# Segment sums copied by another engine, biases preset in halves, node rows loaded a turn earlier

## The edit

The copy of the segment sums from `p_first` to `staged` moves from VectorE to ScalarE, between tanh of chunk c and the first-layer silu of chunk c+2; there are four `staged` buffers in place of two. Slots 0, 1 and 2 of each turn have their bias preset by VectorE, in two halves of 512 columns, one ahead of the message and one behind it; slot 3 alone still has bias matmuls. Node features are loaded and added one turn earlier. In the layer norm at the end, the square root and the reciprocal are done for two pieces at a time, and two of the warm-up matmuls at the end go (two others at the start write the second `p_second` buffer now).

```diff
+PRESETS = 3
...
-        staged = [sb(f"staged{s}", [P, 2, WINDOW]) for s in range(2)]
+        staged = [sb(f"staged{s}", [P, 2, WINDOW]) for s in range(BODY)]
...
             load_x(0, 2)
             load_x(0, 3)
+            load_nodes(0)
 
             for j in range(1, 3):
                 for s in range(SLOTS):
                     sp.wait_ge(first_done, (j - 1) * SLOTS + s + 1)
                     load_x(j, s)
-                wait(sp, x_added, j - 1)
-                load_nodes(j - 1)
+                sp.wait_ge(x_added, j)
+                load_nodes(j)
                 sp.wait_ge(rel_ready, j)
                 load_dst_t(j)
             with sp.Fori(3, CHUNKS // SLOTS - 1) as j:
                 for s in range(SLOTS):
                     sp.wait_ge(first_done, j * SLOTS + (s + 1 - SLOTS))
...
 
                 pool.wait_ge(x_t_in, b * 16 + 16)
                 pool.tensor_tensor(x_t[:, :], x_t[:, :], fours[:, :].broadcast_to([D, P]), ALU.mult).then_inc(x_scaled, 1)
                 cols = bass.ds(b * P, P)
                 pool.wait_ge(x_scaled, b + 1)
-                pool.wait_ge(sums_added, b * (2 * BODY) + 4)
+                wait(pool, sums_added, added)
                 pool.tensor_tensor(sums[0:D, cols], sums[0:D, cols], x_t[:, :], ALU.add).then_inc(x_added, 1)
 
             def add(b, s):
+
                 c = b * BODY + s
+                if isinstance(b, int) and c == 0:
+                    add_nodes(0, 0)
                 at = window_starts(c)
                 pool.wait_ge(sums_staged, c + 1)
                 for h in range(2):
-                    if s == 2 and h == 0:
+                    if s == 0 and h == 0:
                         pool.wait_ge(x_added, b + 1)
+                    if s == 2 and h == 0 and not (isinstance(b, int) and b in (0, BLOCKS - 1)):
+                        pool.wait_ge(x_added, b + 2)
                     wait(pool, sums_added, c * 2 + h)
                     pool.tensor_tensor(sums[:, bass.ds(at[h], WINDOW)], sums[:, bass.ds(at[h], WINDOW)],
-                                       staged[s % 2][:, h, :], ALU.add).then_inc(sums_added, 1)
-                if s == 1:
-                    add_nodes(b)
+                                       staged[s % BODY][:, h, :], ALU.add).then_inc(sums_added, 1)
+                if isinstance(b, int) and b == 0:
+                    if s == 3:
+                        add_nodes(1, 2 * BODY)
+                elif s == 1 and not (isinstance(b, int) and b == BLOCKS - 1):
+                    add_nodes(b + 1, b * (2 * BODY) + 4)
 
             pool.wait_ge(sums_zero, 2)
             pool.wait_ge(sums_third_zero, 1)
...
+            with pool.Fori(1, CHUNKS // BODY - 1) as j:
                 for s in range(BODY):
                     add(j, s)
+            for s in range(BODY):
+                add(BLOCKS - 1, s)
             for f in range(FINALS):
                 if not is_direct(f):
-                    pool.wait_ge(rstd_ready, f + 1)
+                    pool.wait_ge(rstd_ready, f // 2 + 1)
                     pool.wait_ge(y_copied, copies(f))
                     norm(pool, f, y[:, f * FINAL:(f + 1) * FINAL, :], normed)
 
...
@@ -384,6 +395,12 @@
                     act.wait_ge(second_done, c + 1)
                     wait(act, msg_ready, c - 1)
                     second(s, silu_ready, gate_ready)
+                if exists(c - 1):
+                    act.wait_ge(seg_done, c)
+                    if not isinstance(c, int) or c >= BODY:
+                        act.wait_ge(sums_added, c * 2 + 2 - 2 * BODY)
+                    act.activation(staged[(s - 1) % BODY][:, :, :], p_first[(s - 1) % 2][:, :, 0:WINDOW], ACT.Copy)\
+                       .then_inc(sums_staged, 1)
                 if exists(c + 2):
                     if isinstance(j, int) and c == -2:
                         act.wait_ge(b1_in, 16)
...
@@ -411,8 +428,9 @@
                     if not is_direct(f):
                         act.activation(y[:, f * FINAL:(f + 1) * FINAL, :].rearrange("p b d -> p (b d)"), folded(f), ACT.Copy)\
                            .then_inc(y_copied, 1)
-                if f:
-                    cols = slice((f - 1) * FINAL, f * FINAL)
+                if f and f % 2 == 0:
+
+                    cols = slice((f - 2) * FINAL, f * FINAL)
                     act.wait_ge(summed, f)
                     act.activation(stat[:, 1, cols], stat[:, 0, cols], ACT.Sqrt, bias=eps[:, 0:1]).then_inc(std_ready, 1)
 
...
@@ -431,10 +449,10 @@
                 dve.scalar_tensor_tensor(msg[s % 2][:, :, :], gate[s % 2][:, :, :], 1.0, silu[s % 2][:, :, :],
                                          ALU.add, ALU.mult).then_inc(msg_ready, 1)
 
-            def preset(biased):
-
-                dve.tensor_copy(p_second[0][:, :, :, :], bias_two[:, :, :].rearrange("p k (o d) -> p k o d", o=1)
-                                .broadcast_to([P, 2, 2 * TILES, D])).then_inc(biased, 1)
+            def preset(s, o, biased):
+
+                dve.tensor_copy(p_second[s % 2][:, o, :, :], bias_two[:, o, :].rearrange("p (k d) -> p k d", k=1)
+                                .broadcast_to([P, 2 * TILES, D])).then_inc(biased, 1)
 
             def gated(c, s):
                 dve.wait_ge(silu_ready, c + 1)
@@ -449,23 +467,21 @@
                     bases(slice(0, BODY))
                     dve.wait_ge(bias_two_in, 16)
                     dve.wait_ge(second_warm, 1)
-                    preset(biased)
+                    for k in range(2):
+                        for o in range(2):
+                            preset(k, o, biased)
                     dve.wait_ge(dst_t_in, 16)
                     dve.wait_ge(base_ready, 1)
                     relative(0)
                     dve.wait_ge(iota_ready, 1)
-
-                if exists(c) and s % 2 == 0:
+                if exists(c):
+                    presets = (s + 2) % BODY < PRESETS and exists(c + 2)
+                    if presets:
+                        dve.wait_ge(silu_ready, c + 1)
+                        preset(s, 0, biased)
                     gated(c, s)
-                if exists(c - 1):
-                    dve.wait_ge(seg_done, c)
-                    wait(dve, sums_added, c * 2 - 4)
-                    dve.tensor_copy(staged[(s - 1) % 2][:, :, :], p_first[(s - 1) % 2][:, :, 0:WINDOW])\
-                       .then_inc(sums_staged, 1)
-                if exists(c) and s % 2 == 1:
-                    gated(c, s)
-                if s % 2 == 0 and exists(c) and exists(c + 2):
-                    preset(biased)
+                    if presets:
+                        preset(s, 1, biased)
                 if s == 3 and exists(c + 1):
                     dve.wait_ge(dst_t_in, j * 16 + 32)
                     if isinstance(j, int) and j == 0:
@@ -474,6 +490,7 @@
                 if exists(c + 1):
                     if s == 3 or isinstance(j, int) and c == -1:
                         dve.wait_ge(rel_ready, j + 1 + (s + 1) // BODY)
+                    wait(dve, seg_done, c)
                     hot(s + 1, rel[:, bass.ds(c + 1, 1), :], onehot_ready)
                 if exists(c) and s == 0:
                     rel_extremes(j)
...
+            def inverse(n):
+                cols = slice(2 * n * FINAL, (2 * n + 2) * FINAL)
+                dve.wait_ge(std_ready, n + 1)
                 dve.reciprocal(stat[:, 2, cols], stat[:, 1, cols]).then_inc(rstd_ready, 1)
-                if is_direct(f):
-                    dve.wait_ge(rstd_ready, f + 1)
-                    norm(dve, f, folded(f).rearrange("p (b d) -> p b d", d=D), direct_normed)
+
+            def direct(f):
+                dve.wait_ge(rstd_ready, f // 2 + 1)
+                norm(dve, f, folded(f).rearrange("p (b d) -> p b d", d=D), direct_normed)
 
             for f in range(FINALS + 1):
                 if f < FINALS:
                     variance(f)
-                if f:
-                    inverse(f - 1)
+                if f and f % 2 == 0:
+                    inverse(f // 2 - 1)
+                    direct(f - 1)
 
         @block.tensor
         def _(pe):
...
-                warm = pe.matmul(p_second[0][:, o, :, :].rearrange("p t d -> p (t d)"), warm_rows[:, :],
+            for n in range(4):
+
+                warm = pe.matmul(p_second[n // 2][:, n % 2, :, :].rearrange("p t d -> p (t d)"), warm_rows[:, :],
                                  warm_rows[:, :].rearrange("p (o n) -> p o n", o=1).broadcast_to([P, TILES, P]),
                                  start=True, stop=True, skip_group_check=True)
             warm.then_inc(second_warm, 1)
-            keep_warm(6)
+            keep_warm(4)
             pe.wait_ge(w1_in, 16)
 
             def first(s, first_done):
...
                 pe.sem_inc(second_begun, 1)
-                for o in range(2 if s % 2 else 0):
+                for o in range(2 if s % BODY >= PRESETS else 0):
                     rows = slice(D * o, D * o + D)
                     for m in range(2):
```

(66 more changed lines are left out.)

## What the kernel has to compute

```python
def _gated_mlp(x, W1, b1, W2, b2, G1, g1, G2, g2):
    h = silu(x @ W1 + b1)
    h = silu(h @ W2 + b2)
    g = silu(x @ G1 + g1)
    g = sigmoid(g @ G2 + g2)
    return h * g

messages = _gated_mlp(edge_attr_64, W1, b1, W2, b2, G1, g1, G2, g2)
summed = segment_sum(messages, dst, num_segments=12500)
x = layernorm(x + (x + summed), eps=1e-5)     # no scale, no shift
```

## Baseline

| | before |
|---|---|
| median of 3 runs | 978.95 us (978.33 to 979.4) |
| the profiled execution | 980.61 us |
| its span in the profile | 978.5 us |
| TensorE (PE) busy | 962.2 us, 98% of the span |
| VectorE (DVE) busy | 838.8 us, 86% |
| ScalarE (ACT) busy | 835.1 us, 85% |
| GpSimd (POOL) busy | 369.0 us, 38% |
| chain that ended last | PE 96%, DVE 1%, POOL 1% |
| of it, by operation | second layer 38%, first layer 36%, segment sums 18%, bias matmuls 4% |
| ACT silu waiting for PE second layer | 125.2 us in 392 waits |
| granted TensorE clock, 100 to 900 us | 1.00 |

### Profiler output for the unedited kernel

One profiled execution on the slowest core, in us unless ns is written; L12 is line 12 of the kernel. 1 busy time (PEld: TensorE's weight loads), 2 busy tenths in 40 slices (PEclk: granted clock), 3 DMA queues, 4 the chain that ended last, 5 costly groups with the idle time before them and its releaser, 6 DMA issues.

```text
span 978.5 us, 99765 instructions
## 1 busy us (share of the span) xinstructions
PE 962.2 (98%) x41957; PEld 735.8 (75%) x41958; DVE 838.8 (86%) x1710; ACT 835.1 (85%) x1216; POOL 369.0 (38%) x1017
## 2 busy tenths in 40 slices
PE   7999999999999999999999999999999999999996
PEld 4777777777777777777777777777777777777775
DVE  5788888888888888888888888888888888888885
ACT  4888888888888888888888888888888888888885
POOL 7333333333333333333333333333333333333333
PEclk9999999999999999999999999999999999999998
DMA  4344444444344444444344444444444444444423
GB/s 127 102 113 113 120 115 112 114 116 118 111 113 113 118 116 113 114 115 119 112 113 112 116 118 114 113 114 119 114 113 111 116 117 116 113 113 117 116 60 135
DMA packets 81169, 111.41 MB, mean 114 GB/s; under 512 B 22529, under 2 KB 30977, under 8 KB 81154
## 3 DMA queue, kind: packets, MB, share of 16 engines
q1 hardware_dynamic: 80578, 111.03, 41.0%
q10 hardware_dynamic: 576, 0.16, 0.1%
HBM read 107.95 MB, written 3.21 MB: 114 GB/s over the span
## 4 chain that ended last, share of the span: by engine, by line
PE 96%; DVE 1%; POOL 1%; issue 1%; ACT 0%; POOLq 0%; ACTq 0%
PE p_second L625 38%; PE p_first L606 36%; PE p_first L637 18%; PE p_second L617 4%; DVE stat L563 1%; DVE y L199 0%; POOL sums L286 0%; PE p_first L584 0%; DVE stat L568 0%; PE p_second L721 0%; ACT sq L409 0%; POOL bias_rows L303 0%; POOL bias_ones L280 0%; DVE chunk_outside L515 0%; DVE most_outside L516 0%
## 5 line engine op out<-in xcount | busy, mean ns | idle before, releaser
L336 POOL TENSOR_TENSOR sums<-sums,staged 128x48 f32 x784 | 267.0, 341 | 567.1 <-DVE staged L463 500.2
L625 PE MATMUL p_second<-w2g,hidden 64*64 64x64 f32 x25088 | 452.2, 219 | 4.6 <-issue 2.6
L625 PEld LDWEIGHTS p_second<-w2g,hidden 64*64 64x64 f32 x25088 | 441.5, 135 | 12.5 <-issue 6.3
L374 ACT ACTIVATE hidden<-p_first,b1g 128x1024 f32<-128x1024 f32 x392 | 438.6, 1119 | 4.8 <-PE p_first L606 4.8
L606 PE MATMUL p_first<-x_in,w1g 64*64 64x512 f32 x3136 | 426.7, 601 | 0.4 <-issue 0.3
L637 PEld LDWEIGHTS p_first<-onehot,msg 64*64 64x64 f32 x12544 | 262.7, 134 | 212.4 <-issue 204.9
L378 ACT ACTIVATE silu<-p_second 128x512 f32<-128x512 f32 x392 | 234.1, 597 | 125.2 <-PE p_second L625 125.2
L431 DVE SCALAR_TENSOR_TENSOR msg<-gate,silu 128x512 f32<-128x512 f32 x392 | 271.2, 692 | 77.5 <-ACT gate L379 65.9
L637 PE MATMUL p_first<-onehot,msg 64*64 64x48 f32 x12544 | 260.8, 217 | 1.2 <-issue 1.0
L424 DVE TENSOR_TENSOR onehot<-iota,rel 128x384 f32<-128x384 f32 x392 | 248.3, 633 | 14.5
L436 DVE COPY p_second<-bias_two 128x1024 f32<-128x1024 f32 x196 | 238.5, 1217 | 0.0
(11 more groups left out here) (56 smaller groups left out, 87.3 us busy)
## 6 DMA issues: line engine op xcount, KB each, us to landing
x_in<-x_edges SPq DMA_DIRECT2D x392, 256.0 KB, 2.7
x_t<-x_nodes SPq DMA_DIRECT2D x98, 32.0 KB, 2.5
out<-y SPq DMA_DIRECT2D x14, 224.0 KB, 2.6
dst_t<-dst_tiles SPq DMA_DIRECT2D x98, 16.0 KB, 2.1
dst_first<-dst_firsts SPq DMA_DIRECT2D x2, 98.0 KB, 3.3
w1g<-w_first ACTq DMA_DIRECT2D x1, 64.0 KB, 3.3
bias_two<-b_second ACTq DMA_DIRECT2D x1, 64.0 KB, 4.0
w2g<-w_second ACTq DMA_DIRECT2D x1, 32.0 KB, 3.6
```

Source lines behind the costliest of these rows:

```text
L336: pool.tensor_tensor(sums[:, bass.ds(at[h], WINDOW)], sums[:, bass.ds(at[h], WINDOW)], staged[s % 2][:, h, :], ALU.add).then_inc(sums_adde ...
L374: act.activation(hidden[s % 2][:, :, :], p_first[s % 2][:, :, :], ACT.Silu, bias=b1g1[:, 0:1])\
L625: last = pe.matmul(p_second[s % 2][D * h:D * h + D, o, t, :], hidden[s % 2][rows, h, edges], w2g2[rows, :], start=False, stop=True, skip_g ...
```

## On the chip

New time over old: 0.9636, so faster.

| | before | after |
|---|---|---|
| median | 979.96 us (978.33 to 982.85, 6 runs) | 945.31 us (942.67 to 946.82, 6 runs) |
| ratio | | 0.9636, 95% interval 0.9622 to 0.9651 |
| span of the profiled execution | 978.5 us | 941.9 us |
| VectorE busy | 838.8 us, 86% | 854.0 us, 91% |
| ScalarE busy | 835.1 us, 85% | 888.4 us, 94% |

A forecast was written before the change was run, and what follows sets the result against it. The prediction took TensorE to bound the loop: 979 us, less 21.6 for bias sets, plus 3 for returning waits, less 1 for the tail, gives 959. It predicted 960 us, 953 to 973 in 8 cases of 10.

The forecast's parts named there:

- TensorE bounds the kernel in the loop, so only the bias set comes off and a turn of 9.58 us becomes 9.36 us: Loop: the chain of waits is TensorE nearly throughout; a turn of four chunks falls from about 9.58 to 9.36 us.
- Bias set, 98 x 0.22 = 21.6 us: TensorE, loop: one of two four-matmul bias sets leaves each turn, taking 21.6 us off the chain.
- VectorE rises to about 9.1 us of busy time per turn and barely fits: VectorE, loop: half presets add 1.3 us, four copies leave with 0.8 us; 8.56 becomes about 9.1 of 9.36 us.
- ScalarE's copy gives back 3 us: ScalarE, loop: copy of about 0.18 us also waits for the segment sum; 3 us of the saving return as waits.
- The strongest way to a slower kernel: ScalarE, loop: copy held by segment sum costs 0.35 us or more per chunk; about 985 us; chance of slower 0.09.
- The tail gives 1 us: Kernel's end: half as many square roots and reciprocals save about 1 us.

## Review

### Why the prediction was too small

**Main cause of the outcome.** The kernel became 35 us faster for two reasons, worth about 20 and 14 us. One bias set of four matmuls per turn left TensorE: from a kernel with only the copy moved (965.1 us, 9.433 us per turn) to the whole change (945.3 us, 9.233) it is 0.200 us per turn, 19.6 us in 98 turns. The half presets, four buffers and earlier node rows are in that step too and were not run by themselves, but within one kernel a step with a bias set lasts 2.46 us and one without 2.26. And TensorE stopped waiting for VectorE's copy of the segment sums: 0.146 us per turn, 14 us. With the copy alone moved to ScalarE the kernel took 965.1 us where the kernel before took 981.0 beside it; with the copy kept on VectorE, the preset cut in halves and the work reordered it took 964.5 where the kernel before took 980.6. Together, 98 x 0.346 = 34 us, and the remaining 1 us or so is left to the start.

**The step that failed: TensorE bounds the kernel in the loop, so only the bias set comes off and a turn of 9.58 us becomes 9.36 us.** The forecast read the chain, 96% TensorE, to mean that no other engine held it, and its sum had no term for a wait that the change would remove: it was put at nothing, and it was 0.146 us per turn. What is said of the chain beside the profile before, that in a stretch of PE alone no other engine held it, does not hold here. The ends of matmuls are modelled, and a wait of 0.1 us disappears in them: both kernels show TensorE busy for every microsecond of the steady loop (95.80 of 95.80 us), although one turn lasts 0.346 us longer than the other, and the chain of the kernel before has the wait only as a first layer of 0.96 us among others of 0.85 to 0.88. The Trainium skill, "Perfetto Trace Analysis", section "Identifying the Most-Contended Engine", says that for TensorE the matmul busy share is not a good measure of how close one is to the limit. The trace agrees: the busy share is the same in both. What did show the waits was in the timeline of the kernel before: its step with a bias set in one slot lasted 2.46 us and in another 2.54, and in those two slots the first layer began 0.14 to 0.15 us behind the end of VectorE's copy, time after time. Steps of equal work that differ in length say that something else is in them.

The rest of the 15 us nearly cancels: the copy was charged 3 us that it did not cost, the bias set gave 2 us less than forecast and the tail 1 us less.

**Bias set, 98 x 0.22 = 21.6 us.** Right in mechanism and near in size: 0.200 us per turn. With two presets in place of three in the changed kernel (971.65 us), the turn grew by 0.277 us; 0.20 of it is the second bias set, and 0.07 has no explanation here.

**VectorE rises to about 9.1 us of busy time per turn and barely fits.** It fits, but it rose only from 8.37 us (83.69 of 95.80 us in the steady loop, times a turn of 9.579) to 8.50 (88.24 of 95.80, times 9.233). The forecast's base of 8.56 was the whole run's busy time divided by 98 turns, start and end included. The four copies weigh 0.83 us, as estimated (0.8): with the copy alone moved, VectorE is busy 76.62 of 95.80 us, times 9.433, which is 7.54. From that kernel to the changed one VectorE gains 0.96 and not 1.3: four messages per turn go from 745 to 684 ns each and one `rel` from 264 to 183, 0.32 us together. Why they get shorter is not shown.

**ScalarE's copy gives back 3 us.** It gave back nothing that can be seen: TensorE's steps without a bias set last 2.26 us with the copy on ScalarE, and also with the copy on VectorE in the new order. A copy lasts 250 ns alone, more than the 0.18 us estimated, but instructions on ScalarE overlap: its busy time per turn rose from 8.36 to 8.92 us, 0.14 us per copy. Silu's wait for the second layer fell from 125.2 us to 6.4 us, so ScalarE is nearly full now, with 8.92 of 9.233 us a turn. The strongest way to a slower kernel, ScalarE busy for 2.5 us per chunk and setting the pace, did not come: it is busy for 2.23.

**The tail gives 1 us.** From the last `rel` to the end it was 33.0 us before and 33.1 after. The layer norm and what follows, from the first fold matmul on, shrank from 20.9 to 20.1 us, and the last turn ahead of it grew from 12.1 to 13.1. These are single executions: in a kernel that differs from the changed one only by a wait at its start, the stretch from the first fold matmul on took 22.4 us. So a gain of 1 us in the tail is neither shown nor excluded.

**A reorder that moves no time can still remove a wait.** When the copy was put ahead of the message on VectorE, with the preset whole, the kernel took 978.8 us where the kernel before took 981.0 beside it, and a turn was as long as before. The wait for the copy was gone and a wait for the 1.22 us preset, now last of three, had taken its place. With the preset cut in halves, one ahead of the copy and one behind the message, both were gone.

### What to carry to other kernels

A TensorE that is 100% busy and fills the chain can still wait a little on every step: compare the lengths of steps that do equal work, and look for an event that ends at a constant distance ahead of TensorE's group. On an engine that serves several consumers, order the instructions by their deadlines and cut the long one in pieces; the two together were worth 1.6% here with nothing moved off the engine. Busy time does not say whether an order works: in the steady loop VectorE was busy 92% of the time in the kernel of 945 us, and 91% in the one of 1,036 us, where the copy was back on VectorE, behind a half preset and the message.

### What the runs showed of the hardware

GpSimd's addition of the node features (64 x 128) took 466 ns in the kernel before and 986 ns in the kernel after, by means between 400 and 495.8 us, with the same shapes. The scaling ahead of it went from 393 to 779 ns. In a turn of the kernel before, the addition is over when VectorE's message starts; in the kernel after, both start together (timelines: start us, us, what). Before:

```profile
503.62 0.46 POOL L326 TENSOR_TENSOR sums<-sums,x_t 64x128 f32 x1 [0.27 <-POOL x_t L322]
504.18 0.69 DVE L431 SCALAR_TENSOR_TENSOR msg<-gate,silu 128x512 f32<-128x512 f32 x1
```

After:

```profile
482.86 0.68 DVE L449 SCALAR_TENSOR_TENSOR msg<-gate,silu 128x512 f32<-128x512 f32 x1
482.86 0.99 POOL L327 TENSOR_TENSOR sums<-sums,x_t 64x128 f32 x1 [0.27 <-POOL x_t L323]
```

The Trainium skill, "SBUF — State Buffer", section "SBUF: two separate sides", says that VectorE and GpSimd share a port pair as an exclusive lock when VectorE's operation has two inputs in SBUF and GpSimd's reads SBUF, and that the loser blocks. The trace agrees: beside a message of 0.68 us, which reads two tiles in SBUF, the addition takes 0.52 us longer than its mean before; which of the two held the ports is not shown. GpSimd has time to spare (51% busy), and TensorE's step beside it is no longer than the others (2.26 us), so it cost nothing that can be seen.
